# Interleaving q values and their squares per 32-row group, so that the q feature products take 64 columns of TensorE

## The chip, the cores and the metric

The kernel runs on one core of a Trainium2 chip. The metric is the device time of one execution in microseconds (us); lower is better. Five engines work side by side, each through its own instruction list in order: PE (TensorE, matrix products), ACT (ScalarE), DVE (VectorE), POOL (GpSimd) and SP (SyncE, which here issues most transfers). They wait for each other by semaphores alone.

## The reference, cut to what matters

One transformer layer on 16 batches of 512 tokens of 128 features: a linear attention with 16 heads of 8 features and 32 random features each, then a mixture of 8 experts. Both are modulated by rows that come from a condition vector. What the change touches is the feature map of q:

```python
def feature_map(x, orf):                       # x: q or k of one head, 8 features
    m, d_k = orf.shape                         # 32, 8
    proj = x @ orf.T / d_k ** 0.25
    norm = jnp.sum(x * x, axis=-1, keepdims=True) / (2.0 * math.sqrt(d_k))
    return (jnp.exp(proj - norm) + EPS) / math.sqrt(m)
q = feature_map(split(x @ Wq.T + bq), orf)
k = feature_map(split(x @ Wk.T + bk), orf)
kv = jnp.einsum('nlm,nld->nmd', k, v)
out = jnp.einsum('nlm,nmd->nld', q, concatenate([kv, ksum])); out = out[..., :-1] / out[..., -1:]
# x = x + ga * (out @ Wo.T + bo); LayerNorm, modulation, gate: the best expert of each token
# x = x + gb * (gelu(h @ W1[e] + b1[e]) @ W2[e] + b2[e])
```

## The kernel before, in words

The program has two stages. The attention stage goes through 16 passes, one for each batch of 512 tokens, numbered 0 to 15 here (`over_batches`, L91). While PE works on pass b, DVE, ACT and POOL still do the residual, the second LayerNorm, the choice of experts and the scatter of rows for passes b-1 and b-2. The expert stage then goes through 71 blocks of 128 tokens that were gathered by expert (L1285 on PE).

The order of the work is written out by hand, one list for each engine, in a function `batch` per engine. On PE (L1213) a pass is: k feature products (L1103, L1106), transposes of the second LayerNorm of pass b-2 (L1172), v projection (L1088), output projection of pass b-1 (L1164), gate (L1179), **q feature products** (L1116, L1119), a gate transpose (L1185), transposes of the next pass's input (L1075), the k-v product (L1133), the k projection of the next pass (L1083), the ranks of tokens within experts (L1194 to L1197, which wait for the one-hot `oh` of DVE), **the transpose of `kvT`** (L1140, which waits for DVE's `kvT`), the q projection of the next pass (L1083), and the attention products (L1148, L1152, L1155).

ACT (L585) makes exponentials of the k and q features (L570, L575), the modulated input `hT` of the next pass (L532), k and q values and squares of the next pass (L539, L543, L557, L561), and the reciprocal denominators by Ln and Exp (L608, L610). DVE's pass (L967) runs: LayerNorm statistics of pass b+3 (L674, in even passes followed by the moments of two passes), its half of the normalisation (L744), residual and second statistics (L805, L812), choice of experts (L823 to L834), `kvT` (L776), slots (L840 to L851), the copy `kveps` (L786), scale and shift of the second LayerNorm (L695, L706), and the division (L790 to L797), which ends in `oT`, what PE's output projection waits for.

A q feature is exp(orf.q - |q|^2/c). Rows of 128 partitions hold 16 heads of 8 q features. A group of 32 rows (4 heads) is multiplied with `feat_w` (32 x 128) into one PSUM bank, and the squares, in a tile of their own, with `norm_w` into the same bank on top. So there are eight products of 32 rows by 128 columns over 512 tokens, two to a bank, and the four groups lie in different rows of PE:

```python
for c in Q_ORDER:
    at = slice(c * CW, (c + 1) * CW)
    mm(QB[c][:, :], feat_w[at, :], qvals[at, :], start=True, stop=False)
for c in Q_ORDER:
    at = slice(c * CW, (c + 1) * CW)
    mm(QB[c][:, :], norm_w[at, :], qsqs[at, :], start=False, stop=True).then_inc(s_feat, 1)
```

SP (L325) loads x of pass b two passes behind its predecessor of the same parity, the modulation rows of passes 0 to 3 and, in one transfer, of passes 4 to 15, the first expert weights, the second expert weights, and copies gate rows into `pay` (`gate_rows`, L351) once the scatter of three passes ago has landed. POOL scatters the rows of pass b-2 in four indirect transfers (L458).

## Time and profile before

| | |
|---|---|
| median of 3 runs | 375.64 us (374.75 to 376.02) |
| the profiled execution | 376.72 us, of which 374.9 us is its span |
| PE | 353.6 us busy (94%), 4787 matmul instructions |
| DVE, ACT, POOL | 279.0, 270.2, 204.8 us busy |
| attention stage | to about 219 us, one pass every 12.87 us |
| expert stage | from about 219 us on |

The span is the time from the first to the last instruction of one execution; the device time of the same execution is 1.8 us longer. A row of the timeline gives start, duration, engine, line of the program, operation, output <- inputs, form, and in brackets the idle time of the engine ahead of it and what ended that.

### The profile page before, as it was taken

The page shows a single profiled execution, that of the slowest core. Times are in us where ns is not written, and L with a number is a line of the kernel's source. Part 1 is how long each engine was busy: PE and PEld are TensorE (multiplying, and loading weights), DVE is VectorE, ACT ScalarE, POOL GpSimd, SP SyncE. Part 2 cuts the span into 40 slices and gives each one's busy share as a digit, 9 for nine tenths or more (in the row PEclk, how much of TensorE's full clock was granted, in tenths as well). Part 3 has the DMA queues.
Part 4 walks back from the last instruction along what each step waited for, and adds up shares of the span by engine and source line. Part 5 has one row for each costly group of instructions (what it writes and reads, how often), then busy time and mean ns, then how long its engine had stood idle before and what let it go on. Part 6 is the DMA issues. An engine that isn't in the chain of part 4 may idle for free.

```text
span 374.9 us, 13628 instructions
## 1 busy us (share of the span) xinstructions
PE 353.6 (94%) x4787; PEld 272.7 (73%) x4787; DVE 279.0 (74%) x1124; ACT 270.2 (72%) x708; POOL 204.8 (55%) x228
## 2 busy tenths in 40 slices
PE   7799999999999999999999889999989999999990
PEld 6555765666566657656665549999989999999990
DVE  3726988898889889988878878887677765666660
ACT  2687898789778978987897646666656666666650
POOL 2141384675656747846754526646767554555552
PEclk9999999999999999999999969999999999999996
DMA  5577786522222222222222266444556656645200
GB/s 201 193 254 286 229 310 197 188 98 73 94 96 89 73 73 90 94 94 72 91 73 96 94 167 193 117 137 143 183 163 200 203 179 179 165 140 147 81 32 0
DMA packets 30785, 52.38 MB, mean 140 GB/s; under 512 B 4194, under 2 KB 22886, under 8 KB 30336
## 3 DMA queue, kind: packets, MB, share of 16 engines
q1 hardware_dynamic: 24352, 34.47, 30.8%
q0 software_dynamic: 6368, 17.05, 12.1%
q8 instruction: 40, 0.66, 0.7%
q14 instruction: 25, 0.20, 0.2%
HBM read 28.43 MB, written 19.34 MB: 127 GB/s over the span
## 4 chain that ended last, share of the span: by engine, by line
PE 69%; ACT 10%; DVE 4%; issue 4%; DMA 4%; SPq 4%; POOL 3%; DVEq 1%; POOLq 0%; ACTq 0%
PE ps_proj L1280 11%; PE ps_proj L1083 8%; PE ps_feat L1267 6%; PE ps_proj L1116 4%; ACT qf L575 4%; PE ps_feat L1103 4%; PE ps_kv L1155 4%; PE ps_den L1152 4%; PE ps_kv L1164 4%; PE ps_out L1088 3%; PE ps_proj L1119 3%; PE ps_feat L1106 3%; PE ps_den L1267 3%; ACT shared L532 3%; PE ps_kv L1267 3%
## 5 line engine op out<-in xcount | busy, mean ns | idle before, releaser
L496 POOL DMA_INDIRECT out<-kf,modb x71 | 70.3, 990 | 56.8 <-DVE kf L1009 49.9
L458 POOL DMA_INDIRECT experts_lists<-pay,slot x64 | 66.3, 1036 | 46.6 <-DVE slot L851 33.3
L1280 PE MATMUL ps_proj<-w2sb,qf 128*128 x568 | 74.9, 276 | 0.0
L1280 PEld LDWEIGHTS ps_proj<-w2sb,qf 128*128 128x128 f32 x568 | 68.9, 192 | 0.2 <-issue 0.2
L633 ACT ACTIVATE xT<-ps_out 128x128 f32<-128x128 f32 x71 | 19.7, 278 | 48.1 <-PE ps_out L1260 48.1
L1004 DVE TENSOR_TENSOR kf<-ps_proj,firsts_sb 128x128 f32<-128x128 f32 x71 | 20.7, 291 | 35.9 <-PE ps_proj L1280 23.7
L1267 PE MATMUL ps_feat<-xT,shared 128*128 128x128 f32 x288 | 40.2, 285 | 1.8 <-ACT xT L633 0.9
L641 ACT ACTIVATE qf<-ps_feat,shared 128x128 f32<-128x128 f32 x144 | 40.9, 375 | 0.0
L1267 PEld LDWEIGHTS ps_feat<-xT,shared 128*128 128x128 f32 x288 | 36.5, 199 | 3.3 <-issue 2.6
L437 POOL TENSOR_TENSOR rstd<-ve,mhalf 128x4 f32<-128x4 f32 x16 | 16.8, 1048 | 33.3 <-DVE ve L668 33.3
L1083 PE MATMUL ps_proj<-shared,wsb 128*128 128x512 f32 x62 | 33.3, 620 | 1.3 <-ACT shared L532 0.6
L575 ACT ACTIVATE qf<-ps_proj 128x512 f32<-128x512 f32 x32 | 17.4, 595 | 20.5 <-PE ps_feat L1119 20.5
L935 DVE COPY shared<-firsts_sb 128x516 f32 x71 | 30.5, 429 | 2.0 <-issue 1.8
L1103 PEld LDWEIGHTS ps_feat<-feat_w,shared 32*128 32x128 f32 x256 | 19.7, 186 | 14.0 <-ACT shared L543 14.0
L1103 PE MATMUL ps_feat<-feat_w,shared 32*128 32x128 f32 x256 | 26.7, 283 | 0.5 <-ACT shared L543 0.5
L1103 PE MATMUL ps_proj<-feat_w,shared 32*128 32x128 f32 x256 | 26.5, 283 | 0.0
L1106 PE MATMUL ps_feat<-csb,shared 32*128 32x128 f32 x256 | 25.1, 270 | 0.0
L1106 PE MATMUL ps_proj<-csb,shared 32*128 32x128 f32 x256 | 24.9, 270 | 0.0
L1007 DVE TENSOR_TENSOR kf<-kf,modb 128x128 f32<-128x128 f32 x71 | 20.9, 294 | 2.5
L1009 DVE TENSOR_TENSOR kf<-kf,modb 128x128 f32<-128x128 f32 x71 | 20.8, 293 | 2.4
L706 DVE SCALAR_TENSOR_TENSOR pay<-pay,rstd,modb 128x128 f32<-128x128 f32 x64 | 21.9, 405 | 0.5
L429 POOL TENSOR_TENSOR rstd<-ve,mhalf 128x8 f32<-128x8 f32 (+1 forms) x9 | 13.6, 1508 | 15.1 <-DVE ve L668 9.9
(185 smaller groups left out, 951.7 us busy)
## 6 DMA issues: line engine op xcount, KB each, us to landing
modb<-experts_lists SPq DMA_DIRECT2D x71, 196.0 KB, 2.6
xall<-in_x SPq DMA_DIRECT2D x16, 256.0 KB, 4.1
pay<-modb SPq DMA_DIRECT2D x16, 256.0 KB, 2.6
modb<-modulation_rows SPq DMA_DIRECT2D x1, 3072.0 KB, 12.3
firsts_sb<-in_firsts SPq DMA_DIRECT2D x1, 2576.0 KB, 11.1
experts_lists<-padding SPq DMA_DIRECT2D x9, 196.0 KB
out<-kf,modb POOLq DMA_INDIRECT x71, 2.7
modb<-modulation_rows SPq DMA_DIRECT2D x1, 1024.0 KB, 6.4
```

The lines of the kernel that those rows point to most:

```text
L458: g_.indirect_dma_start(out=lists, in_=pay[b.home][:, t, :], in_offset=None, out_offset=bass.IndirectOffsetOnAxis(ap=slot[b.home][:, t:t + ...
L496: g_.indirect_dma_start(out=rows_out, in_=yb[u], in_offset=None, out_offset=bass.IndirectOffsetOnAxis(ap=token, axis=0), bounds_check=last ...
L575: a.activation(qf[:, Q_ORDER[n], :], QB[Q_ORDER[n]][:, :], ACT.Exp).then_inc(s_exp, 1)
L641: ins = a.activation(g[k % R4][:, c * P:(c + 1) * P], HID[k % R4][:, c * P:(c + 1) * P], ACT.Gelu, bias=firsts_c[k % R4][:, WB1 + c:WB1 + ...
L706: ins = v.scalar_tensor_tensor(out=h2, in0=h2, scalar=rstd2[:, t:t + 1], in1=modb[:, b.v, SB, :], op0=ALU.mult, op1=ALU.add)
L935: v.tensor_copy(firsts_c[k % R4], firsts_sb[:, bass.ds(expert[k] * WB, WB2)]).then_inc(s_fc, 1)
L1007: v.tensor_tensor(y, y, xin[u][:, GT:GT + D], ALU.mult).then_inc(s_yst, 1)
L1083: mm((bank or PJ[i])[:, :], wsb[:, i * P:(i + 1) * P], hT[:], start=True, stop=True).then_inc(s_proj, 1)
L1103: mm(QB[c][:, tokens], kvals[at, tokens], feat_w[at, :], start=True, stop=False)
L1106: ins = mm(QB[c][:, tokens], ksqs[at, tokens], norm_w[at, :], start=False, stop=True)
L1267: ins = mm(HID[u % R4][:, c * P:(c + 1) * P], firsts_c[u % R4][:, c * P:(c + 1) * P], xT[u % 2][:], start=True, stop=True)
L1280: ins = mm(Y[u % 2][:, 0:D], g[u % R4][:, c * P:(c + 1) * P], w2sb[:, bass.ds(e * DFF + c * D, D)], start=(c == 0), stop=(c == FC - 1))
```

## The change

`mix_q` on SP: once q values (then their squares) of a pass are there, four transfers from SBUF to SBUF put them into a tile `qmix` with two halves. In half n, rows of parity n of each group hold q values, rows of the other parity squares. The columns of the q weight matrix are permuted on the host to fit, so that half n of a group holds two of its four heads, values and squares. A weight tile `feat_q` (made once by DVE) has the matching rows of orf and of the norm. The eight products are now one per group and half, 32 rows by 64 columns, each complete by itself, and the two halves of a group write partitions 0 to 63 and 64 to 127 of one bank:

```diff
 def q_features(b, first=False):
-    pe.wait_ge(s_qsq, b.v + 1)
-    pe.wait_ge(s_exp, 2 * NC * b.v + NC)
-    for c in Q_ORDER:
-        at = slice(c * CW, (c + 1) * CW)
-        mm(QB[c][:, :], feat_w[at, :], qvals[at, :], start=True, stop=False)
-    for c in Q_ORDER:
-        at = slice(c * CW, (c + 1) * CW)
-        mm(QB[c][:, :], norm_w[at, :], qsqs[at, :], start=False, stop=True).then_inc(s_feat, 1)
+    pe.wait_ge(s_qmix, 64 * (b.v + 1))
+    if first:
+        pe.wait_ge(s_modr, 1)
+        pe.wait_ge(s_fq, 1)
+        pe.wait_ge(s_exp, 2)
+    else:
+        pe.wait_ge(s_exp, 2 * NC * b.v + NC)
+    bank = QB0 if first else QB
+    for c in Q_ORDER:
+        at = slice(c * CW, (c + 1) * CW)
+        for n in range(2):
+            ins = mm(bank[c][n * HP:(n + 1) * HP, :], feat_q[at, n, :], qmix[at, n, :],
+                     start=True, stop=True)
+        ins.then_inc(s_feat, 1)
...
+def mix_q(v):
+    sp.wait_ge(s_qst, v + 1)
+    for n in range(2):
+        sp.dma_start(qmix[n::2, n, :], qvals[n::2, :]).then_inc(s_qmix, 16)
+    sp.wait_ge(s_qsq, v + 1)
+    for n in range(2):
+        sp.dma_start(qmix[1 - n::2, n, :], qsqs[n::2, :]).then_inc(s_qmix, 16)
...
-load_rows(EARLY_ROWS, B, s_mbl)
-sp.dma_start(firsts_sb[:], firsts).then_inc(s_w1, 16)
-sp.dma_start(w2sb[:, :].rearrange("p (e c d) -> p e c d", e=E, c=FC),
-             w2.rearrange("e (c p) d -> p e c d", p=P)).then_inc(s_w2, 16)
+mix_q(0)
+sp.wait_ge(s_mrow, 16)
+load_rows(0, EARLY_ROWS, s_mb)
...
+for v in range(1, B):
+    mix_q(v)
+    if v + EARLY_ROWS + 1 < B:
+        load_x_behind(v + EARLY_ROWS + 1)
+    if v <= (B - EARLY_ROWS) // LATE_ROWS:
+        late_rows(v - 1)
...
+    if 2 <= v < 2 + E:
+        load_firsts(v - 2)
+    if v >= HOMES:
...
+        gate_rows(v)
+    if 5 <= v < 5 + E:
+        load_w2(v - 5)
...
 copy_xT(0, 0)
+a.preload_act_table_set("gelu_and_others")
...
-nc = bacc.Bacc("TRN2", target_bir_lowering=False, num_devices=1)
+nc = bacc.Bacc("TRN2", target_bir_lowering=False, num_devices=1, dynamic_dma_scratch_size=4096)
```

The other parts: the rows of passes 4 to 15 come in four pieces, and both sets of expert weights in eight (one per expert), one piece after each `mix_q`; the waits for them follow. In pass 0 alone the q products go to the banks of `ps_den` and `ps_gate` in place of `ps_proj`, so they wait for two k exponentials, not four (`QB0`). ACT's table for gelu is loaded by hand right after the first transposed block of the expert stage was copied. The scratch for POOL's transfer descriptors shrinks to 4096 bytes per partition.

On PE, in the middle of the attention stage (a pass from 3 on; `ps_proj` and `ps_feat` are two banks each), before:

```order
L1179 MATMUL ps_gate<-h2T,wsb 32x128 x3
L1116 MATMUL ps_proj<-qvals,feat_w 128x512 [waits features_ready,q_squares_ready]
L1116 MATMUL ps_proj<-qvals,feat_w 128x512
L1116 MATMUL ps_feat<-qvals,feat_w 128x512 x2
L1119 MATMUL ps_proj<-qsqs,csb 128x512 x2
L1119 MATMUL ps_feat<-qsqs,csb 128x512 x2
L1185 MATMUL ps_gate<-csb,lgT 128x128 [waits gateT_ready]
```

The same place on PE in the changed program:

```order
L1225 MATMUL ps_gate<-h2T,wsb 32x128 x3
L1161 MATMUL ps_proj<-qmix,feat_q 64x512 [waits features_ready,q_mix_ready]
L1161 MATMUL ps_proj<-qmix,feat_q 64x512 x3
L1161 MATMUL ps_feat<-qmix,feat_q 64x512 x4
L1231 MATMUL ps_gate<-csb,lgT 128x128 [waits gateT_ready]
```

Eight products stay eight, each with 64 output partitions in place of 128, and the wait for ACT's squares has become one for the transfers. On SP, at the start, after the loads of x for passes 2 and 3, before:

```order
L348 DMA modulation_rows<-modrow 16x512 [waits mod_rows_ready]
L343 DMA modb<-modulation_rows 128x2048 [waits mod_rows_out]
L329 DMA xall<-in_x 128x512 [waits x_in_even]
L329 DMA xall<-in_x 128x512 [waits x_in_odd]
L355 DMA pay<-modb 128x4x128 [waits pool_setup,mod_rows_in]
L355 DMA pay<-modb 128x4x128 x2
```

And in the changed program:

```order
L356 DMA modulation_rows<-modrow 16x512 [waits mod_rows_ready]
L361 DMA qmix<-qvals 64x512 [waits q_values_ready]
L361 DMA qmix<-qvals 64x512
L364 DMA qmix<-qsqs 64x512 [waits q_squares_ready]
L364 DMA qmix<-qsqs 64x512
L351 DMA modb<-modulation_rows 128x2048 [waits mod_rows_out]
L337 DMA xall<-in_x 128x512 [waits x_in_even]
L370 DMA pay<-modb 128x4x128 [waits pool_setup,mod_rows_in]
L370 DMA pay<-modb 128x4x128 x2
L337 DMA xall<-in_x 128x512 [waits x_in_odd]
L361 DMA qmix<-qvals 64x512 [waits q_values_ready]
```

The four transfers of pass 0 now stand ahead of the load of the early modulation rows, and the three gate row copies and one load of x ahead of the transfers of pass 1.

## Rows read from the trace of the kernel before

**Rows 1.** Page, part 1: busy time, share of the span, instructions of each engine.
```profile
PE 353.6 (94%) x4787; PEld 272.7 (73%) x4787; DVE 279.0 (74%) x1124; ACT 270.2 (72%) x708; POOL 204.8 (55%) x228
```
**Rows 2.** Windows: stretch, length, busy time of PE, PEld, DVE, ACT, POOL; clock; DMA.
```profile
106.00:132.00 26.00, 25.76 (x443) 16.32 (x441) 22.85 (x99) 22.07 (x46) 16.81 (x19) 1.00 0.24 84
210.00:226.00 16.00, 11.89 (x144) 7.08 (x145) 12.54 (x53) 8.42 (x21) 5.41 (x7) 0.79 0.54 154
```
**Rows 3.** Timeline of PE: end of pass 6, then pass 7.
```profile
98.96 0.31 PE L1140 MATMUL ps_den<-csb,kvT 128*128 128x128 f32 x1
...
106.94 0.70 PE L1116 MATMUL ps_proj<-qvals,feat_w 32*128 32x512 f32 x2
...
107.88 0.62 PE L1119 MATMUL ps_proj<-qsqs,csb 32*128 32x512 f32 x2
...
108.31 0.62 PE L1119 MATMUL ps_proj<-qsqs,csb 32*128 32x512 f32 x2
...
111.83 0.31 PE L1140 MATMUL ps_den<-csb,kvT 128*128 128x128 f32 x1
...
113.07 1.05 PE L1152 MATMUL ps_den<-qf,kvm 128*32 128x512 f32 x8
```
**Rows 4.** Timeline of ACT: pass 7.
```profile
108.93 1.08 ACT L575 ACTIVATE qf<-ps_proj 128x512 f32<-128x512 f32 x2 [1.22 <-PE ps_feat L1119]
...
115.76 0.61 ACT L561 ACTIVATE qsqs<-qvals 128x512 f32<-128x512 f32 x1
```
**Rows 5.** Timeline of DVE: passes 6 and 7.
```profile
96.92 0.18 DVE L823 TENSOR_TENSOR lg<-ps_gate,rsb 128x32 f32<-128x32 f32 x1
...
98.14 0.48 DVE L776 SCALAR_TENSOR_TENSOR kvT<-ps_kv,csb 128x64 f32<-128x64 f32 x2
99.15 0.21 DVE L840 TENSOR_REDUCE ohsum<-oh 128x8 f32<-128x32 bf16 x1 [0.53 <-PE ps_gate L1197]
...
109.24 0.19 DVE L823 TENSOR_TENSOR lg<-ps_gate,rsb 128x32 f32<-128x32 f32 x1 [0.27 <-PE ps_gate L1185]
...
110.75 0.48 DVE L776 SCALAR_TENSOR_TENSOR kvT<-ps_kv,csb 128x64 f32<-128x64 f32 x2 [0.20 <-PE ps_kv L1133]
```
**Rows 6.** Timeline of SP at the start: one issue takes this long.
```profile
2.59 0.43 SPq L329 DMA_DIRECT2D xall<-in_x  x1
```
**Rows 7.** DMA issues, whole span: transfer, count, KB each, median us from issue to landing.
```profile
modb<-modulation_rows SPq DMA_DIRECT2D x1, 1024.0 KB, 6.4
...
modulation_rows<-modrow SPq DMA_DIRECT2D x1, 32.0 KB, 1.6
```
**Rows 8.** DMA issues between 36 and 38 us.
```profile
xall<-in_x SPq DMA_DIRECT2D x2, 256.0 KB, 2.5
```
**Rows 9.** DMA issues between 109.4 and 109.6 us.
```profile
pay<-modb SPq DMA_DIRECT2D x1, 256.0 KB, 4.3
```
**Rows 10.** DMA queues between 95 and 200 us: packets, MB, share of 16 engines.
```profile
q8 instruction: 15, 0.25, 1.0%
```
**Rows 11.** Timeline, all engines: pass 0.
```profile
13.94 0.63 ACT L561 ACTIVATE qsqs<-qvals 128x512 f32<-128x512 f32 x1
...
17.68 0.70 PE L1116 MATMUL ps_proj<-qvals,feat_w 32*128 32x512 f32 x2 [1.14 <-ACT kf L570]
```
**Rows 12.** Timelines of POOL and ACT: what follows the early modulation rows.
```profile
19.76 1.64 POOL L429 TENSOR_TENSOR rstd<-ve,mhalf 128x8 f32<-128x8 f32 x1 [5.16 <-DMA modb<-modulation_rows]
...
26.84 0.86 ACT L526 ACTIVATE shared<-xall,shift,rstd 128x128 f32<-128x128 f32 x2
```
**Rows 13.** Timeline of PE: last pass and the first blocks.
```profile
212.90 1.12 PE L1133 MATMUL ps_kv<-kf,v 128*32 128x65 f32 x64 [0.44 <-DVE pay L805]
...
222.94 1.76 PE L1267 MATMUL ps_feat<-xT,shared 128*128 128x128 f32 x8 [0.46 <-ACT xT L633]
...
225.56 1.13 PE L1267 MATMUL ps_den<-xT,shared 128*128 128x128 f32 x8 [0.75 <-ACT xT L633]
```
**Rows 14.** Timeline of ACT: the same place.
```profile
222.81 1.28 ACT L641 ACT_TABLE_LOAD   x1
```

More of the change, by code:

```diff
@@ L76 @@
 R_BO, R_GB = 0, D
-R_END = R_GB + E
+R_ORFQ = R_GB + E
+R_NORMQ = R_ORFQ + P
+R_END = R_NORMQ + P
 class Batch:
@@ L162, in build @@
         qsqs = sb("qsqs", [P, L])
+        qmix = sb("qmix", [P, 2, L])
         kf = sb("kf", [P, LT, NC, 2, HP + 1])
@@ L360, in load_x_behind, with late_rows, load_firsts, load_w2 @@
                 load_x(b, b % 2)
+            def late_rows(piece):
+                if piece:
+                    sp.wait_ge(s_mbl, 16 * piece)
+                lo = EARLY_ROWS + LATE_ROWS * piece
+                load_rows(lo, lo + LATE_ROWS, s_mbl)
+            def load_firsts(e):
+                sp.dma_start(firsts_sb[:, e * WB:(e + 1) * WB], firsts[:, e * WB:(e + 1) * WB]).then_inc(s_w1, 16)
+            def load_w2(e):
+                sp.dma_start(w2sb[:, e * DFF:(e + 1) * DFF].rearrange("p (c d) -> p c d", c=FC),
+                             w2[e].rearrange("(c p) d -> p c d", p=P)).then_inc(s_w2, 16)
@@ L371, in _ @@
-            for b in range(EARLY_ROWS + 4, B):
-                load_x_behind(b)
-            sp.dma_start(firsts_sb[:], firsts).then_inc(s_w1, 16)
-            sp.wait_ge(s_pset, 3 + HOMES)
-            sp.dma_start(lists[PADROW:PADROW + P, :], padding[:]).then_inc(s_pad, 16)
-            sp.wait_ge(s_mbl, 16)
-            gate_rows(HOMES)
-            sp.dma_start(w2sb[:, :].rearrange("p (e c d) -> p e c d", e=E, c=FC),
-                         w2.rearrange("e (c p) d -> p e c d", p=P)).then_inc(s_w2, 16)
+            load_x_behind(EARLY_ROWS + 1)
@@ L387, in load_block @@
                 sp.dma_start(xin[u], lists[bass.ds(row, P), :]).then_inc(s_xin[u], 16)
-            for v in range(HOMES + 1, B):
-                gate_rows(v)
             for v in range(KNOWN - HOMES, KNOWN):
@@ L465, in batch @@
                     pool.wait_ge(s_mb, 16)
-                if b.v == EARLY_ROWS:
-                    pool.wait_ge(s_mbl, 16)
+                if b.v >= EARLY_ROWS and (b.v - EARLY_ROWS) % LATE_ROWS == 0:
+                    pool.wait_ge(s_mbl, 16 * ((b.v - EARLY_ROWS) // LATE_ROWS + 1))
                 if not first:
@@ L571, in k_feature, with q_feature @@
                     .then_inc(s_exp, 1)
-            def q_feature(b, n):
+            def q_feature(b, n, first=False):
                 act.wait_ge(s_feat, 2 * NC * b.v + NC + n + 1)
-                a.activation(qf[:, Q_ORDER[n], :], QB[Q_ORDER[n]][:, :], ACT.Exp).then_inc(s_exp, 1)
+                c = Q_ORDER[n]
+                a.activation(qf[:, c, :], (QB0 if first else QB)[c][:, :], ACT.Exp).then_inc(s_exp, 1)
             def h2T_copy(b):
@@ L594, in batch @@
                 v_values(b)
-                q_feature(b, 0)
-                q_feature(b, 1)
+                q_feature(b, 0, first)
+                q_feature(b, 1, first)
                 if not last:
                     modulate(b + 1)
-                q_feature(b, 2)
-                q_feature(b, 3)
+                q_feature(b, 2, first)
+                q_feature(b, 3, first)
                 kvm_copy(b)
@@ L972, in batch @@
                     dve.wait_ge(s_mb, 16)
-                if b.v == EARLY_ROWS + 1:
-                    dve.wait_ge(s_mbl, 16)
+                if b.v > EARLY_ROWS and (b.v - 1 - EARLY_ROWS) % LATE_ROWS == 0:
+                    dve.wait_ge(s_mbl, 16 * ((b.v - 1 - EARLY_ROWS) // LATE_ROWS + 1))
                 eps_values(b)
@@ L993, in _ @@
                 .then_inc(s_bo, 1)
+            v.scalar_tensor_tensor(out=feat_q[:, :, :], in0=rsb[:, R_ORFQ:R_ORFQ + P].rearrange("p (n m) -> p n m", n=2),
+                                   scalar=float(DH ** -0.25),
+                                   in1=rsb[:, R_NORMQ:R_NORMQ + P].rearrange("p (n m) -> p n m", n=2),
+                                   op0=ALU.mult, op1=ALU.add).then_inc(s_fq, 1)
             normalise1(start + 1)
@@ L1136, in kv_product, with kv_transpose @@
                 ins.then_inc(s_kv, 1)
-            def kv_transpose(b):
+            def kv_transpose(b, first=False):
                 pe.wait_ge(s_kvT, b.v + 1)
+                if first:
+                    pe.wait_ge(s_exp, NC + 1)
                 tr(G[:, 0:P], kvT[:], ident).then_inc(s_kvt, 1)
@@ L1236, in batch @@
                     rank(b + -2, first=third)
-                kv_transpose(b)
+                kv_transpose(b, first)
                 if not last:
@@ L1369 @@
     rows = np.concatenate([a(L0_attn_bo), a(L0_ffn_gate_b)])
-    rows = np.ascontiguousarray(np.broadcast_to(rows, (P, R_END)))
+    rows = np.concatenate([np.broadcast_to(rows, (P, R_ORFQ)), np.zeros((P, 2 * P), np.float32)], axis=1)
+    source = np.zeros(P, np.int64)
+    for c in range(NC):
+        for n in range(2):
+            for i in range(CW // 2):
+                value, square = c * CW + 2 * i + n, c * CW + 2 * i + 1 - n
+                j, dim = i // DH, i % DH
+                source[value] = (4 * c + 2 * n + j) * DH + dim
+                rows[value, R_ORFQ + n * HP + j * M:R_ORFQ + n * HP + (j + 1) * M] = a(L0_attn_orf)[:, dim]
+                rows[square, R_NORMQ + n * HP + j * M:R_NORMQ + n * HP + (j + 1) * M] = -1.0 / (2.0 * DH ** 0.5)
+    w[:, W_Q:W_Q + P] = w[:, W_Q:W_Q + P][:, source]
+    w[:, W_BIAS + 1] = w[source, W_BIAS + 1]
     firsts = np.zeros((P, E, WB), np.float32)
```

20 lines of the change are left out of this document (12 added, 8 removed).

## The prediction

> **What bounds the kernel now.** I began with the page's busy times: PE is busy 94% of the span, DVE 74%, ACT 72% [rows 1]. Then the windows, stage by stage: in two passes of the attention stage PE is busy 25.76 of 26 us, DVE 22.85, ACT 22.07 [rows 2]. Then the timelines of a middle pass. PE transposes `kvT` at 98.96 and again at 111.83 [rows 3]: a pass takes 12.87 us. I measure everything from that transpose, called K, since ACT's work on the next q values starts behind it. PE has no gap worth naming, so PE sets the pass; but the reader should see how little room DVE has. In pass 7 DVE waits twice ahead of `kvT` (0.27 and 0.20 us). In pass 6, where it also works out moments, it goes from the choice of experts to `kvT` without a wait, and its only idle time, 0.53 us, comes behind [rows 5]. So an even pass is bounded twice.
>
> **The products (the main gain).** Before, the first wave of q products starts at 106.94 and the last two waves at 107.88 and 108.31, 0.43 apart; ACT's exponential starts at 108.93, 1.99 after the start, having idled 1.22 [rows 3, 4]. There are four waves, and each holds one matmul of each of the four groups (the rows shown are those of two): the trace has two matmuls for each product, once for values and once for squares. After, each of eight products has its two matmuls in a tile of PE of its own (4 groups of rows x 2 halves of columns). If all eight run at once there are two waves: 2 x 0.43 = 0.86 less. No row shows row groups and column halves mixed. The lower bound is 0: the halves of a group take turns. The upper bound is 0.86. I take 0.86, because groups of 32 rows run at once in this very place, and four column groups do in the attention products: eight matmuls of 512 columns in 1.05 us [rows 3].
>
> How much of 0.86 arrives at the next K depends on DVE. In pass 7 its two waits are PE's, 0.47 in all. Without them `kvT` would start at 110.28 and end at 110.76; some 0.08 later (my estimate for the hop to PE) K could come at 110.84, 0.99 earlier than it does. 0.86 fits. In pass 6 `kvT` ends at 98.62, K is at 98.96: only 0.34 - 0.08 = 0.26 can be gained, as nothing ahead of it on DVE waits for PE. DVE's own start of the round hangs on K of the pass before, through `oT`, so the rest does not add up over passes. Moments come in passes 2, 4, ... 12 (six times 0.26 = 1.6). Passes 3, 5, ... 13 and 14, where DVE has less to do, gain 0.86 each: 7 x 0.86 = 6.0. Pass 15 gains nothing: its k-v product already waits 0.44 for DVE's residual [rows 13], and PE would only wait longer.
>
> **The transfers (what has to hide).** ACT's squares end at 115.76 + 0.61 = 116.37; PE reaches the next q products one pass after 106.94, at 119.81. So 3.44 us are there, and that stretch holds no q product, so it stays when the pass shrinks. SP issues two transfers for the squares; those for the values go out ahead of them and cost nothing. I take 0.05 to start (my estimate) and 0.43 between two issues, as one load's issue took [rows 6]. A transfer of 64 rows of 2 KB stands between a 32 KB one (1.6 us to landing, [rows 7]) and a 256 KB one with the same 2 KB rows (2.5 us, [rows 8]). I take 2.5: landing at 116.85 + 2.5 = 119.35, 0.46 ahead of PE. Cost: nothing, with 0.46 us as the cover. The high bound is 4.3 us, what one gate row copy took [rows 9]; it would make the products 1.34 late. I think such cases meet an instruction fetch, which comes 15 times in 105 us [rows 10], every 7.0 us; the trace does not prove it. With about 1.5 us exposed in each of 16 passes that is 3.4 passes, late by 0 to 1.3, and part of it falls in even passes, where PE has room. I charge 1.0 in all, between 0 and 4.
>
> Here a rule of the Trainium skill speaks against the change. Two transfers of 256 KB that SP issued close together both landed in 2.5 us [rows 8], so a second one costs little more than its issue. The page "DMA: Bandwidth & Descriptors", section "Rules for kernel authors", says of two transfers to disjoint partition halves not to bother, as they serialize, and to use one transfer over 128 partitions; taken to the letter, the second half would land a whole transfer later, and the sum would come to about 386 (rival 2). The row disagrees with that reading, and by the row I keep the 0.46 us of cover, and 367.8.
>
> **Pass 0.** Squares end at 14.57 [rows 11]; the last transfer is issued near 15.05 and lands near 17.55, as the products started at 17.68, behind all four k exponentials. The new banks only help if the transfers are in time. The gain is 0.86 + 0.1, or less than nothing if the first instruction fetches collide; I take 0.5 (bounds -0.7 and 1.1). **Pass 1.** There PE has no gate and no transposes ahead of the q products, and the transfers stand in SP's queue behind three gate row copies and a load of x (1 MB). I take 0.45 of the 0.86 (bounds -0.4 and 0.86). The early modulation rows are now issued behind the four transfers, at about 15.5 in place of 13.3 (19.7 less the 6.4 they take, [rows 7]): POOL's power at 19.76 starts some 2.2 later and ends near 23.9; ACT takes its result at 26.84 [rows 12], or 1 us sooner now: hidden, with 2 us left. What is queued behind them (the gate rows) has a pass to spare.
>
> **The seam.** ACT loads its table for 1.28 us between two pieces of work [rows 14], and PE waits 0.75 for the copy of the third block, against 0.46 for the second, where no table is in the way [rows 13]. Loaded earlier, in ACT's idle time, that is 0.75 - 0.46 = 0.3. The clock stands at 0.79 of full in that stretch [rows 2], half speed for part of it after PE's waits; if PE waits longer in pass 15, it could fall sooner. I enter 0 (bounds -1.5 and 1.5).
>
> **Loads in pieces, scratch.** x, expert weights and late rows are all there passes before their use, as before, and each piece is issued behind the pass's `qmix` transfers, so it cannot delay those. 0. The smaller scratch could make POOL wait for room; POOL is busy 55% [rows 1]. 0.
>
> **Sum.** 6.0 + 1.6 + 0.5 + 0.45 + 0.3 - 1.0 = 7.9, off the profiled execution's 376.72 (its span and 1.8 around it): 368.9. The median of the runs shown, 375.64, is 1.1 below that execution, so I forecast 367.8.
>
> **Rivals.**
> 1. The column halves do not run at once. For: no row shows that mixture. Against: both kinds of tile run at once by themselves. With three waves the gain is 0.43: 7 x 0.43 + 1.6 and about 0.7 for the rest, less 0.5: some 371. With four waves, 0: about 375.
> 2. **Slower.** The two halves of the squares follow each other, each in full. Landing is then 0.05 + 2 x 2.5 = 5.05 after the squares, 1.6 late in every pass, more than the 0.86 won: 14 passes x 0.75 = 10 more, about 386. The point that decides is a landing 3.44 + 0.86 = 4.3 after the squares; past it the change loses. Against it: the two loads that landed in 2.5 [rows 8]. This is the case that the cited rule describes.
> 3. Between the two: the second half lands 0.4 to 0.8 late in most passes, as scatters and loads share the engines: 371 to 375.
> 4. DVE does not hold the even passes back, as its waits hide more than I see, and nothing lands late: 14 x 0.86 + 1.3 = 13.3 less, 362 to 363.
>
> **How the numbers follow.** Forecast (365.5 to 370.5) 0.62; rival 1 0.14 (0.09 with three waves, 0.05 with four); rival 2 0.09; rival 3 0.09; rival 4 0.06. The range reaches from 363.5 to 373.5: it leaves out rival 2, four waves, a third of rival 3 and half of rival 4, about 0.2. A difference of 0.3%, 1.1 us, is about what a measurement of this kernel can tell from no change. Faster: 0.62 + 0.06 + 0.09 + 0.08 = 0.85. Same: four waves and the end of rival 3, 0.06. Slower: rival 2, 0.09.
>
> **What would show it.** In the changed profile: q products from start to ACT's exponential in 1.13 us, two waves; the wait for `qmix` below 0.1 us in most passes, and 1 us in a few; passes of about 12.0 us (odd) and 12.6 (even), with PE waiting for `kvT` in the even ones; K of pass 14 about 8 us earlier; the third block's wait near 0.46. The prediction is wrong if the products still take four waves, if PE waits for `qmix` in every pass, or if even passes shrink as much as odd ones.

## Result, and the profile after

The changed kernel takes 365.12 us in the median (363.44 to 366.42, 9 runs) against 375.79 for the kernel before (374.75 to 377.63, 10 runs): ratio 0.9705, interval 0.968 to 0.9729, 10.7 us faster. Measured once more beside later experiments it took 366.32, ratio 0.9734 (0.9697 to 0.9771). The forecast was 367.8 in 363.5 to 373.5. The time lies in the range, but one of its two large gains was not in the sum: 4.16 us at the very end of the program, from the smaller scratch. The case that I had called likeliest, 365.5 to 370.5, lies just above the median. In the experiments medians take in slow runs and ratios do not, and of the profiled executions that of experiment 10 alone (369.15 us) is a slow one.

PE's timeline of pass 7, in answer to [rows 3]:

```profile
99.24 0.33 PE L1186 MATMUL ps_den<-csb,kvT 128*128 128x128 f32 x1
...
107.25 0.66 PE L1161 MATMUL ps_proj<-qmix,feat_q 32*64 32x512 f32 x4
107.28 0.66 PE L1161 MATMUL ps_feat<-qmix,feat_q 32*64 32x512 f32 x4
107.70 0.64 PE L1161 MATMUL ps_proj<-qmix,feat_q 32*64 32x512 f32 x4
107.75 0.61 PE L1161 MATMUL ps_feat<-qmix,feat_q 32*64 32x512 f32 x4
...
111.25 0.31 PE L1186 MATMUL ps_den<-csb,kvT 128*128 128x128 f32 x1
```

and ACT's, in answer to [rows 4]:

```profile
108.36 1.08 ACT L608 ACTIVATE qf<-ps_proj 128x512 f32<-128x512 f32 x2 [0.36 <-PE ps_feat L1161]
```

There are two waves, each of eight matmuls that start together, 0.45 apart; from the first to the exponential it is 1.11 us (1.99 before). The pass takes 111.25 - 99.24 = 12.01. The same subtraction for every pass, in this execution:

| pass | 1 | 2 | 3 | 4 | 5 | 6 | 7 | 8 | 9 | 10 | 11 | 12 | 13 | 14 | 15 |
|---|---|---|---|---|---|---|---|---|---|---|---|---|---|---|---|
| before | 12.22 | 12.83 | 12.87 | 12.87 | 12.87 | 12.87 | 12.87 | 12.87 | 12.87 | 12.87 | 12.87 | 12.87 | 12.98 | 12.87 | 13.27 |
| after | 11.33 | 12.47 | 12.36 | 12.57 | 11.99 | 13.03 | 12.02 | 12.53 | 12.02 | 12.62 | 12.02 | 12.53 | 12.02 | 12.17 | 13.36 |

What PE waited for in passes 1 to 14 (line, what it waited for: us in total, times, longest):

```profile
PE ps_proj L1161 <- DMA qmix<-qsqs: 2.1, 5, 0.6
PE ps_kv L1210 <- DVE oT L831: 0.7, 3, 0.3
PE ps_gate L1240 <- DVE oh L868: 0.3, 1, 0.3
PE ps_proj L1121 <- ACT shared L564: 0.2, 1, 0.2
```

All five waits for `qmix` lie in even passes (4, 8, 10, 12, 14). In an even pass VectorE sets the end. In pass 8 it goes into `kvT` without a wait, ends it at 123.25 + 0.48 = 123.73, and K follows at 123.78:

```profile
123.25 0.48 DVE L810 SCALAR_TENSOR_TENSOR kvT<-ps_kv,csb 128x64 f32<-128x64 f32 x2
```

Pass 0 is another matter:

```profile
20.29 0.65 PE L1161 MATMUL ps_den<-qmix,feat_q 32*64 32x512 f32 x2 [2.25 <-DMA qmix<-qsqs]
```

There the products wait 2.25 us for the squares and start 7.89 after the first projection; before, 6.78.

The end of the program is where the trace surprised me. The last store of GpSimd in the timeline, under the line with the span:

```profile
core 0 of [0], span 366.0 us
...
362.44 0.98 POOL L528 DMA_INDIRECT out<-kf,modb  x1 [0.30 <-issue]
```

From its start to the end of the span it is 3.6 us; in the profile before the last store starts at 367.19 in a span of 374.9, 7.7. The trace has a record of GpSimd's `DRAIN`, the last instruction of its list that takes time; the record begins 0.9 ahead of that of the last store and runs nearly to the end of the span (start, duration, end):

```
before  GpSimd DRAIN  366.27  8.42  374.69
after   GpSimd DRAIN  361.52  4.26  365.78
```

**The account of this execution** (376.72 before, 367.81 after, 8.9 less): the first projection comes 1.50 later (12.40, 10.90), with PE's granted clock at half (1.2 of 2.4 GHz) from 7.78 to 11.20; from there to the first transpose K it is 13.08 in place of 11.53, 1.55 lost; passes 1 to 14 gain 7.9, pass 15 loses 0.1; from the last K to the drain it is 151.0 in both; the drain gains 4.16. The sum is 8.9.

### The profile page after: what moved, and what is told of

It is laid out like the page before. It is cut to its first block, busy times and chain, and to the rows that moved or that the text cites. A ratio compares the mean times of both kernels' runs of the same rounds, so it can differ in the third digit from the quotient of the medians.

```text
span 366.0 us, 13714 instructions
## 1 busy us (share of the span) xinstructions
PE 343.1 (94%) x4787; PEld 264.7 (72%) x4787; DVE 278.5 (76%) x1125; ACT 270.6 (74%) x708; POOL 203.7 (56%) x228
## 4 chain that ended last, share of the span: by engine, by line
PE 51%; DVE 16%; ACT 10%; DMA 7%; issue 7%; SPq 5%; POOL 3%; DVEq 1%; POOLq 0%; ACTq 0%
PE ps_proj L1326 11%; PE ps_feat L1313 7%; PE ps_proj L1121 6%; DMA qmix<-qsqs 3%; PE ps_den L1313 3%; ACT qf L608 3%; PE ps_proj L1161 3%; PE ps_kv L1313 3%; ACT shared L564 2%; PE ps_kv L1210 2%; PE ps_kv L1201 2%; PE ps_den L1198 2%; DVE pay L740 2%; PE ps_feat L1141 2%; POOL out L528 2%
## 5 line engine op out<-in xcount | busy, mean ns | idle before, releaser
L490 POOL DMA_INDIRECT experts_lists<-pay,slot x64 | 65.0, 1015 | 40.5 <-DVE slot L885 24.8
L608 ACT ACTIVATE qf<-ps_proj 128x512 f32<-128x512 f32 x30 | 16.3, 594 | 7.8 <-PE ps_feat L1161 7.8
```

Source lines behind the costliest of these rows:

```text
L490: g_.indirect_dma_start(out=lists, in_=pay[b.home][:, t, :], in_offset=None, out_offset=bass.IndirectOffsetOnAxis(ap=slot[b.home][:, t:t + ...
L608: a.activation(qf[:, c, :], (QB0 if first else QB)[c][:, :], ACT.Exp).then_inc(s_exp, 1)
```

## Experiments

Each kernel was timed in five rounds beside the kernel before. In the table "to K0" is the time from the first projection to the first transpose, "K0 to K15" that of the fifteen passes, "drain" GpSimd's `DRAIN`, all from the profiled execution.

| kernel | median us | ratio to before (95%) | to K0 | K0 to K15 | drain |
|---|---|---|---|---|---|
| before | 375.79 | 1 | 11.53 | 192.84 | 8.42 |
| after | 365.12 | 0.9705 (0.968-0.9729) | 13.08 | 185.03 | 4.26 |
| after, again | 366.32 | 0.9734 (0.9697-0.9771) | 13.03 | 186.31 | 4.26 |
| scratch alone | 371.94 | 0.9886 (0.9843-0.9929) | 11.53 | 193.15 | 4.26 |
| seam and scratch back | 369.64 | 0.9823 (0.9774-0.9873) | 11.91 | 184.93 | 8.42 |
| old products | 370.55 | 0.9849 (0.9813-0.9886) | 10.55 | 193.17 | 4.25 |
| no wait for the mix | 363.68 | 0.9664 (0.9627-0.9701) | 11.58 | 184.79 | 4.25 |
| short moments | 362.93 | 0.9665 (0.9627-0.9704) | 13.06 | 184.10 | 4.26 |
| first pass plain | 365.0 | 0.9676 (0.9628-0.9724) | 10.55 | 187.15 | 4.25 |
| scratch of 2048 | 365.81 | 0.9714 (0.966-0.9768) | 11.61 | 185.05 | 3.31 |
| whole loads | 373.14 | 0.9935 (0.99-0.9969) | 11.99 | 193.15 | 4.26 |
| squares earlier | 367.76 | 0.9805 (0.9774-0.9837) | 13.52 | 188.40 | 4.26 |
| both | 365.07 | 0.9727 (0.9691-0.9763) | 10.55 | 188.97 | 3.31 |
| loads wait | 364.21 | 0.9665 (0.9626-0.9704) | 10.55 | 187.94 | 3.32 |

**1. The scratch alone**, on the kernel before:

```diff
-    nc = bacc.Bacc("TRN2", target_bir_lowering=False, num_devices=1)
+    nc = bacc.Bacc("TRN2", target_bir_lowering=False, num_devices=1, dynamic_dma_scratch_size=4096)
```

> The kernel before with a descriptor scratch of 4096 bytes and nothing else. Theory 1 (the scratch sets how long GpSimd drains at the end): the drain that ends the program takes 4.3 us in place of 8.4, nothing ahead of it moves, and the time falls by 4.1 us, from 375.8 to 371.6. Theory 2 (the prediction's: the scratch does nothing, the shorter drain comes from the other transfers of the change): drain 8.4, time 375.8 within 0.3%.

371.94, against 371.6 by theory 1. The last store in its timeline, with the span:

```profile
core 0 of [0], span 370.6 us
...
367.02 0.98 POOL L496 DMA_INDIRECT out<-kf,modb  x1 [0.30 <-issue]
```

It starts 0.17 from where it stood before, and 3.6 us are left behind it. The passes are as before (K0 to K15 193.15). So the drain goes with the scratch, and with nothing else in the change.

**2. Seam and scratch back**, on the changed kernel:

```diff
-            a.preload_act_table_set("gelu_and_others")
-    nc = bacc.Bacc("TRN2", target_bir_lowering=False, num_devices=1, dynamic_dma_scratch_size=4096)
+    nc = bacc.Bacc("TRN2", target_bir_lowering=False, num_devices=1)
```

> The changed kernel with the scratch and the table load of the seam as they were before. Theory 1 (scratch 4.1, seam 0.3): 365.1 + 4.4 = 369.5 us; the drain at the end takes 8.4, the third expert block waits 0.75 again in place of 0.46. Theory 2 (neither matters for the time): 365.1 within 0.3%, drain 4.3.

369.64, drain 8.42: theory 1 to 0.1 us. PE's third block here:

```profile
217.34 1.13 PE L1312 MATMUL ps_den<-xT,shared 128*128 128x128 f32 x8 [1.39 <-ACT xT L666]
```

and in the changed kernel:

```profile
220.52 1.13 PE L1313 MATMUL ps_den<-xT,shared 128*128 128x128 f32 x8 [0.46 <-ACT xT L666]
```

With the early table load the wait is 0.46, as forecast. Without it the table cost 0.9 here and 0.3 in the kernel before [rows 13], where the blocks around ran at half clock and came later anyway. The time that the seam is worth lies within the noise of the medians.

**3. Old products**: interleaving and 64-column products undone, the rest kept.

```diff
-                pe.wait_ge(s_qmix, 64 * (b.v + 1))
+                pe.wait_ge(s_qsq, b.v + 1)
...
                 for c in Q_ORDER:
                     at = slice(c * CW, (c + 1) * CW)
-                    for n in range(2):
-                        ins = mm(bank[c][n * HP:(n + 1) * HP, :], feat_q[at, n, :], qmix[at, n, :],
-                                 start=True, stop=True)
-                    ins.then_inc(s_feat, 1)
+                    mm(bank[c][:, :], feat_w[at, :], qvals[at, :], start=True, stop=False)
+                for c in Q_ORDER:
+                    at = slice(c * CW, (c + 1) * CW)
+                    mm(bank[c][:, :], norm_w[at, :], qsqs[at, :], start=False, stop=True).then_inc(s_feat, 1)
```

> The changed kernel with the q products of before, two of 128 columns to a block of 32 rows, from values and squares as they lie, without the interleaving transfers; loads in pieces, first chain, seam and scratch stay changed. Theory 1 (the products carry the gain of the passes): products to first exp 1.99 us again, odd passes 12.9 and even ones 12.8 from transpose to transpose, so passes 2 to 14 lose 7 x 0.86 + 6 x 0.26 = 7.6 us, and pass 0 gains about 1 us, since it waits for no transfer: some 371.7 us. Theory 2 (the loads in pieces and the first chain gave the gain): passes stay at 12.0 and 12.5, 364 to 365 us.

370.55, and in PE's and ACT's timelines the four waves of before:

```profile
92.62 0.70 PE L1157 MATMUL ps_proj<-qvals,feat_w 32*128 32x512 f32 x2
...
93.16 0.59 PE L1157 MATMUL ps_proj<-qvals,feat_w 32*128 32x512 f32 x2
...
93.59 0.59 PE L1160 MATMUL ps_proj<-qsqs,csb 32*128 32x512 f32 x2
...
94.02 0.59 PE L1160 MATMUL ps_proj<-qsqs,csb 32*128 32x512 f32 x2
```

```profile
94.64 1.08 ACT L606 ACTIVATE qf<-ps_proj 128x512 f32<-128x512 f32 x2 [1.11 <-PE ps_feat L1160]
```

The fifteen passes take 193.17 again, as in the kernel before: the products carry all that the passes gained, pieces and order of the loads none. And K0 comes 0.98 sooner than before. The q products of pass 0 start 15.89 - 10.10 = 5.79 after the first projection, against 6.78, and their wait for the k exponentials is 0.16 in place of 1.14 [rows 11]:

```profile
15.89 0.66 PE L1157 MATMUL ps_den<-qvals,feat_w 32*128 32x512 f32 x1 [0.16 <-ACT kf L600]
```

That is what the new banks were made for; the banks alone were not tried on the kernel before. In the eight executions with transfers in pass 0 the same stretch takes 11.58 to 13.52. So the change gives pass 0 about a microsecond and takes more than that back.

**4. No wait for the mix**: two buffers, each pass but the first multiplies those of the pass before (its attention then uses the q features of the pass before). The wait for a pass's own transfers moves to the q projection behind them, and the profile shows no wait of PE there.

```diff
-                pe.wait_ge(s_qmix, 64 * (b.v + 1))
+                pe.wait_ge(s_qmix, 64 * max(b.v, 1))
...
-                        ins = mm(bank[c][n * HP:(n + 1) * HP, :], feat_q[at, n, :], qmix[at, n, :],
+                        ins = mm(bank[c][n * HP:(n + 1) * HP, :], feat_q[at, n, :], qmix[max(b.v - 1, 0) % 2][at, n, :],
```

> The changed kernel with two interleaved buffers: every pass but the first multiplies the interleaved values of the pass before, so it never waits for its own transfers (the attention of a pass then uses the q features of the pass before it). Theory 1 (the late transfers, 0.2 to 0.6 us in even passes and 0.5 in pass 15, lie beside VectorE's longer chain of those passes): even passes stay at 12.5 us and the time falls by 0.5 us at most, to 364.6 to 365.1. Theory 2 (the lateness is paid as it is seen, as the term of -1.0 in the sum): the time falls by 1.5 to 2.6 us, to 362.5 to 363.6, and even passes shorten by 0.2 to 0.6 each.

The passes say theory 1: K0 to K15 is 184.79, 0.24 under the first execution of the changed kernel, and even passes stay at 12.5 (12.47, 12.52, 13.03, 12.52, 12.61, 12.53). The median, 363.68, lies below what theory 1 gave, where theory 2 stood; but its interval meets that of the changed kernel, and the trace shows no passes that would pay for it; from the last K to the drain, where the edit changes nothing, this execution was 1.6 shorter. Against the second execution of the changed kernel it is 1.5: there pass 4 waited 1.6 us, more than VectorE's chain covers, and took 13.50. So late transfers cost between 0.2 and 1.5 us, from one execution to the next.

**5. Short moments**: the statistics of x read 16 columns of 128 from the third batch on.

```diff
-                    ins = v.bn_stats(st1[:, slot * LT + t, :], ln_row(b, 0, t))
+                    ins = v.bn_stats(st1[:, slot * LT + t, :], ln_row(b, 0, t) if b.v < 2 else ln_row(b, 0, t)[:, 0:16])
```

> The changed kernel whose statistics of x read 16 of the 128 columns from the third batch on, so that VectorE has about 1.2 us less to do in a pair of passes (the output then rests on other statistics). Theory 1 (in even passes VectorE's chain from statistics to kvT sets the end): even passes fall from 12.5 to 12.0 us from transpose to transpose, six of them, so 365.1 - 3 = 362 us, and the wait for kvT goes. Theory 2 (the late transfers hold the even passes, 0.2 to 0.6 us each): even passes stay above 12.3, 364 to 365 us, and PE waits for the interleaved squares as before.

Neither theory alone. K in PE's timeline:

```profile
34.37 0.27 PE L1186 MATMUL ps_den<-csb,kvT 128*128 128x128 f32 x1
46.35 0.33 PE L1186 MATMUL ps_den<-csb,kvT 128*128 128x128 f32 x1
...
67.58 0.66 PE L1161 MATMUL ps_proj<-qmix,feat_q 32*64 32x512 f32 x4 [1.30 <-DMA qmix<-qsqs]
71.59 0.31 PE L1186 MATMUL ps_den<-csb,kvT 128*128 128x128 f32 x1
```

Pass 2 falls from 12.47 to 11.98 and pass 6 from 13.03 to 12.52, by the half microsecond that VectorE was given: there it set the end. In passes 4 and 10 the squares come 1.30 and 0.93 late, and each K stands 4.01 behind the first product (71.59 - 67.58), as in an odd pass: now the transfers set it, 13.23 and 12.84. An even pass has two bounds within half a microsecond, and lifting one finds the other. The six even passes together gain 0.56, not 3. The median, 362.93, is near theory 1's, but its interval meets that of the changed kernel.

**6. First pass plain**: pass 0 alone from values and squares as they lie, no transfer for it.

```diff
-            mix_q(0)
...
                 if first:
+                    pe.wait_ge(s_qsq, 1)
...
+                    for c in Q_ORDER:
+                        at = slice(c * CW, (c + 1) * CW)
+                        mm(QB0[c][:, :], feat_0[at, :], qvals[at, :], start=True, stop=False)
+                    for c in Q_ORDER:
+                        at = slice(c * CW, (c + 1) * CW)
+                        mm(QB0[c][:, :], rsb[at, R_NORM0:R_NORM0 + P], qsqs[at, :], start=False, stop=True)\
+                            .then_inc(s_feat, 1)
+                    return
```

> The changed kernel whose first pass alone takes its q products from values and squares as they lie (two of 128 columns, as before the change), with a third block of weights in the rows; no transfer is made for pass 0, so the modulation rows start to load at once. Theory 1 (the wait of 2.0 to 2.4 us for the first transfers is on the path): products to exp 1.99 in place of 1.12, but no wait; the first transpose comes 1.3 us earlier after the first projection (10.6 us, as with the old products, in place of 11.6 to 11.9), 363.8 us. Theory 2 (another wait takes its place, the rows for GpSimd or the start itself): no change, 365.1 within 0.3%.

The start is theory 1's. The median, 365.0, does not tell the two apart: its interval (0.9628 to 0.9724, or 361.6 to 365.2 us) holds both forecasts. K0 comes 10.55 after the first projection, 1.0 to 3.0 sooner than in the executions with transfers there; but K0 to K15 takes 187.15:

```profile
66.41 0.66 PE L1171 MATMUL ps_proj<-qmix,feat_q 32*64 32x512 f32 x4 [1.39 <-DMA qmix<-qsqs]
```

Pass 4 waits 1.39, and passes 7, 8, 10, 11, 12 and 14 wait 0.4 to 0.8. In this execution that loses the gain at the start. Whether the edit makes those transfers late is not shown: in the second execution of the changed kernel pass 4 waits 1.56.

**7. Scratch of 2048**, one number in the changed kernel (`dynamic_dma_scratch_size=2048`).

> The changed kernel with a descriptor scratch of 2048 bytes in place of 4096. Theory 1 (the drain at the end grows in a straight line with the scratch, 4.16 us for 12288 bytes): the drain takes 4.26 - 0.69 = 3.6 us, 364.4 us in all. Theory 2 (the smaller ring makes GpSimd wait for room at each indirect transfer): scatters and stores take longer than 1 us each, and the blocks of the expert stage come more than 1.90 us apart: slower by several us. Theory 3 (a floor is reached): as with 4096.

The drain falls to 3.31, by 0.95, more than the 0.69 of theory 1's line. But its record begins later here, 0.63 ahead of the last store's in place of 0.92:

```profile
core 0 of [0], span 360.8 us
...
357.92 0.98 POOL L528 DMA_INDIRECT out<-kf,modb  x1 [0.30 <-issue]
```

From the start of the last store to the end of the span it is 2.9 us, against 3.6 with 4096 bytes and 7.7 with the default. So 0.7 arrives in the time, and that is theory 1's. Stores take 997 ns each (994 with 4096): no wait for room. The median, 365.81, does not show 0.7 us in its interval.

**8. Whole loads**: late rows, first and second expert weights in one transfer each, where their first pieces were.

```diff
-                if v <= (B - EARLY_ROWS) // LATE_ROWS:
-                    late_rows(v - 1)
+                if v == 1:
+                    load_rows(EARLY_ROWS, B, s_mbl)
...
-                if 2 <= v < 2 + E:
-                    load_firsts(v - 2)
+                if v == 2:
+                    sp.dma_start(firsts_sb[:], firsts).then_inc(s_w1, 16)
...
-                if 5 <= v < 5 + E:
-                    load_w2(v - 5)
+                if v == 5:
+                    sp.dma_start(w2sb[:, :].rearrange("p (e c d) -> p e c d", e=E, c=FC),
+                                 w2.rearrange("e (c p) d -> p e c d", p=P)).then_inc(s_w2, 16)
```

> The changed kernel with the late modulation rows (12 rows, 3 MB broadcast), the first expert weights (2.6 MB) and the second (2.1 MB) each in one transfer again, issued where their first pieces were. Theory 1 (transfers behind a long one wait for it): the interleaved values of two to four passes land up to 10 us late, K to K of those passes grows to 15 us and more, 375 to 390 us in all. Theory 2 (short transfers pass a long one at a share of the engines): waits of 1 to 2 us in four to six passes, 368 to 371 us. Theory 3 (the prediction's zero for the pieces, taken at its word): 365.1 within 0.3%.

373.14, 8 us slower than with pieces. SP's issues and PE's products of pass 6:

```profile
83.55 0.80 SPq L415 DMA_DIRECT2D w2sb<-in_w  x1
86.57 4.93 SPq L361 DMA_DIRECT2D qmix<-qvals  x2
91.55 1.37 SPq L364 DMA_DIRECT2D qmix<-qsqs  x1
```

```profile
97.51 1.13 PE L1162 MATMUL ps_proj<-qmix,feat_q 32*64 32x512 f32 x4 [5.35 <-DMA qmix<-qsqs]
```

The two issues of the values take 4.93 us in place of 1.1, and the squares can only follow. The median lies between the two theories' ranges; the mechanism is theory 1's, but for one load of the three: the second weights, issued 3 us ahead of a pass's transfers. Pass 6 takes 20.11, and behind the wait PE's granted clock is at half from 96.2 to 103.0 (its matmuls take 1.13 in place of 0.66). The other two went out right behind a pass's transfers; passes 2 to 4 are 0.6 longer together.

**9. Squares earlier**: between logarithm and exponential of the normaliser.

```diff
+                if not last:
+                    q_squares(b + 1)
                 act.wait_ge(s_denp, b.v + 1)
                 a.activation(rden[:], den[:], ACT.Exp, scale=-1.0).then_inc(s_rden, 1)
-                if not last:
-                    q_squares(b + 1)
```

> The changed kernel with the squares of q computed between the logarithm and the exponential of the normaliser, 0.55 to 0.7 us earlier on ScalarE; rden then comes 0.55 later, and VectorE took it up 0.55 us after it was ready. Theory 1 (the lateness is the squares' own, and VectorE has that slack): the products start 7.98 us after a transpose in all passes in place of 8.1 to 8.55, even passes stay at 12.5 (VectorE), so transpose 0 to transpose 15 gains 0.2 us at most: 364.9 to 365.1. Theory 2 (rden becomes late for VectorE): even passes grow to 12.6 to 13, 366 to 368 us.

Theory 2. VectorE's timeline in an odd pass:

```profile
102.69 0.76 DVE L824 SCALAR_TENSOR_TENSOR ps_den<-ps_den,kveps,rden 128x512 f32<-128x512 f32 x1 [0.32 <-ACT rden L645]
```

VectorE had 0.2 us of slack there, not 0.55: most even passes grow to 12.9, odd ones to 12.24, and pass 4 is still late by 0.42.

**10. Both**: first pass plain, squares earlier, scratch of 2048.

> The changed kernel with the first pass from values and squares as they lie, the squares of q before the exponential of the normaliser, and a scratch of 2048. Theory 1 (each keeps its own gain once the lateness that the first pass's version met in passes 4, 7, 8, 11 and 14 is gone): first transpose 10.55 us after the first projection, transpose 0 to 15 184.8 us, drain 3.3: 1.3 + 0.2 + 0.95 under the changed kernel, 362.7 us. Theory 2 (the lateness of the first pass's version comes from what is moving on the transfer engines, not from the squares' place): transpose 0 to 15 again above 186.5, 364.2 us or more.

365.07, no better than the changed kernel: K0 to K15 is where theory 2 had it, but mostly because the passes pay what experiment 9 paid; the transfers stay late in passes 4, 8, 12 and 14 (0.67 at most).

**11. After, again.**

> The changed kernel once more, beside the two above on the same chip. All theories: 365.1 us within 0.5%; transpose 0 to 15 185.0 us, waits for the interleaved squares in pass 0 and in even passes only, drain 4.26. A start without a stretch at half clock should bring the first transpose 11.6 to 11.9 us behind the first projection in place of 13.1.

Passes 3 and 7 waited too (0.4 and 0.3), so "even passes only" was wrong, and pass 4 waited 1.56; the first K came 13.03 behind the first projection, again with a stretch at half clock.

**12. Loads wait**: first pass plain, scratch of 2048, and a pass's loads issued once its `qmix` is there.

```diff
                 mix_q(v)
+                sp.wait_ge(s_qmix, 64 * v)
                 if v + EARLY_ROWS + 1 < B:
                     load_x_behind(v + EARLY_ROWS + 1)
```

> The version with the first pass from values and squares as they lie and a scratch of 2048, in which the loads of a pass (x, late modulation rows, expert weights) are issued only when the interleaved values and squares of that pass have landed; squares in the place of the change. Theory 1 (the squares are late because x, 256 KB, and the pieces behind it, up to 768 KB, share the transfer engines with them): the products start 7.98 to 8.1 us after the transpose in every pass, transpose 0 to 15 takes 184.8 us, first transpose 10.55 us behind the first projection, drain 3.3: 362.5 us. Theory 2 (the squares take that long by themselves, or a late load of x or of rows makes another engine wait): transpose 0 to 15 stays above 186 us, 364 us or more.

Theory 2 for the cause: K0 to K15 is 187.94, and passes 4 and 10 wait 1.26 and 1.19 although x now goes out behind; passes 1, 5 and 8 wait 0.67 to 0.87 too. SP around the products of pass 10:

```profile
134.23 0.62 SPq L372 DMA_DIRECT2D pay<-modb  x1
134.90 0.63 SPq L390 DMA_DIRECT2D w2sb<-in_w  x1
136.10 1.14 SPq L363 DMA_DIRECT2D qmix<-qvals  x2
137.86 2.34 SPq L366 DMA_DIRECT2D qmix<-qsqs  x2
```

The gate copy waits for a scatter, the weight piece behind it in SP's queue waits with it, and both go out 1 to 2 us ahead of the values; the two issues of the squares take 2.34 in place of 1.1. But that pair does not tell late passes from others. Pass 4 has no weight piece ahead of it, and in the changed kernel the gate copy goes out 5.4 us ahead of the squares in pass 9, which does not wait (122.94 and 128.37), and 5.6 ahead in pass 10, which does (134.76 and 140.37). What does tell them apart, in nearly all cases, is an instruction fetch. Here are the DMA queues of this run in the 3.4 us behind the squares' end, in pass 4 (62.3 to 65.7 us; queue, packets, MB, share of the 16 engines):

```profile
q0 software_dynamic: 64, 0.20, 15.9%
q8 instruction: 1, 0.02, 1.7%
```

and in pass 10 (137.8 to 141.2):

```profile
q0 software_dynamic: 92, 0.25, 19.3%
q8 instruction: 1, 0.02, 2.6%
```

In pass 9 (125.8 to 129.2), without a wait, queue q8 has no packet. In the first execution of the changed kernel such a packet comes there in passes 4, 8, 10 and 12, and all four wait; of the other ten, 14 alone does (0.22). In the seven executions with the squares in their place (after, after again, experiments 2, 5, 6, 7 and 12), passes 1 to 14, PE waits 0.2 us or more in 31 of 35 passes with such a packet and in 9 of 63 without one. Pass 1 has one in experiment 12 alone, and waits there alone. No run moved a fetch, so this points to the cause and does not show it by an experiment. 364.21 is the lowest median of a kernel that computes the whole reference, but its interval (0.9626 to 0.9704) meets that of the changed kernel, so it is not shown to be better.

## Why the prediction held, and where it did not

- **The products, +6.0 and +1.6.** Two waves, 1.11 us to the exponential: as forecast. Passes 3, 5, ... 13 and 14 gained 5.6 and the even ones 1.4; most odd passes 0.85 and most even ones 0.25 to 0.36. Two passes fell short: 3 (0.51) and 6 (-0.16), both because VectorE lost half a microsecond there (last section). That VectorE bounds the even passes is shown by experiments 4 and 5, passes 2 and 6 above all. Rival 4, which denied it, had 362 to 363: the measured median lies between it and the forecast, but not by its way.
- **Pass 1, +0.45.** It gained 0.89, all of the products' share.
- **Late transfers, -1.0 (0 to -4).** 0.2 to 1.5 by the two executions. The first execution's waits all fell in even passes, where VectorE's chain covers up to half a microsecond (not in 14, which has no moments). The cause that I suspected, an instruction fetch, has the rows behind it: a wait in 31 of 35 passes with a fetch, in 9 of 63 without (experiment 12). No run tested it, and the nine others have another cause, which stays open.
- **Rival 2** and the rule behind it. Had the halves of the squares followed each other in full, every pass would have waited 1.6 us by the prediction's sum. PE waited in five of passes 1 to 14, 0.64 at most (eight and 1.56 in the second execution). The Trainium skill's page "DMA: Bandwidth & Descriptors", section "Rules for kernel authors", says that the halves share the same engines and serialize. At 128 KB each they were there in time in the other passes, so here a second half does not cost a whole transfer.
- **Pass 0, +0.5 (-0.7 to 1.1).** Wrong in sign: from first projection to K0 0.05 to 0.46 longer at full clock, and 1.5 to 2.0 with the half-clock stretch that four of eight executions had there. With the old products the banks gave 0.98 (experiment 3), where the prediction had 0.1 for an earlier start. The transfers, which I had landing 3.0 us after the squares (14.57 to 17.55), were there 4.2 after them in the changed profile (16.07 to 20.29). So the lead of the banks was lost, and more. SP's and ACT's timelines show why:

```profile
15.44 2.10 SPq L361 DMA_DIRECT2D qmix<-qvals  x2
17.58 1.24 SPq L364 DMA_DIRECT2D qmix<-qsqs  x2
```

```profile
15.44 0.63 ACT L593 ACTIVATE qsqs<-qvals 128x512 f32<-128x512 f32 x1
```

In pass 0 the squares end 0.63 after the values are there, while SP is still issuing the values, which takes 2.10 in place of 1.1. So the squares go out 1.51 after their end, not 0.05; from there to the products it is 2.71, near the 0.43 + 2.5 that I had. In all eight executions with these transfers that last stretch is 2.71 or 2.72, while the delay of the issue runs from 1.31 to 1.93 and PE's wait from 2.05 to 2.67 with it. The step that failed there is "those for the values go out ahead of them and cost nothing". It holds in a middle pass (pass 4: values out at 64.45, squares at 66.22, 0.02 after their end), where a late product is a matter of the transfer. Why two issues take 2.1 us here was not tested.
- **Loads in pieces, 0.** Right against the kernel before (experiment 3), but not by my reason: a piece behind a gate copy does come out ahead of the next pass's transfers. Beside the interleaving, the pieces are worth 8 us (experiment 8).
- **Seam, +0.3.** The wait fell as forecast, to 0.46, but from the last K to the drain it is 151.0 before and after, so the 0.3 does not show in the time.
- **Scratch, 0: the step that failed.** 4.16 us. I asked only whether a smaller scratch could make GpSimd wait for room while it runs, and took the end of the span as given, though the profile of the kernel before ends with 7.7 us from the start of the last store. With the scratch of before, the changed kernel would take about 365.1 + 4.2 = 369.3; experiment 2, without the early table load too, took 369.6. Both lie in my likeliest case, 1.5 and 1.8 above its forecast. So the median came out 2.7 below the forecast by a gain that the sum did not hold: that part is luck.

## What to carry to other kernels

Read what lies between the last piece of work and the end of the span, as one reads any other stage; here it was 2% of the time and one number's worth. When two transfers go out through one queue, ask how far apart their inputs become ready: the second waits for the first one's issue. When a transfer is put into a loop whose bound has half a microsecond of slack, what matters is what else is on the engines when it goes out, instruction fetches and the queues of all engines that issue, and that is read from the rows of the DMA queues at that time, in passes that wait and in passes that do not. Where two engines bound alternate passes, an improvement counts in full only in those that the improved engine bounds alone.

## What the runs showed of the hardware

**The drain of GpSimd.** With default, 4096 and 2048 bytes of scratch for its transfers' descriptors the program's last drain took 8.42, 4.26 and 3.31 us, the same to 0.01 in each kernel with that size; from the start of the last store to the end of the span it is 7.7, 3.6 and 2.9.

**VectorE beside GpSimd.** In passes 3 and 6 VectorE began its scaling of `pay` some 0.3 us later behind K than in passes 4, 5, 7 and 8 of the same execution, and ended it half a microsecond later. Pass 3, and pass 7 for comparison, of the changed kernel (VectorE's timeline):

```profile
52.26 1.68 DVE L740 SCALAR_TENSOR_TENSOR pay<-pay,rstd,modb 128x128 f32<-128x128 f32 x4
...
102.00 1.38 DVE L740 SCALAR_TENSOR_TENSOR pay<-pay,rstd,modb 128x128 f32<-128x128 f32 x4
```

and GpSimd's:

```profile
53.32 0.47 POOL L477 TENSOR_TENSOR wo<-wsb,modb 128x128 f32<-128x128 f32 x1
...
103.20 0.48 POOL L477 TENSOR_TENSOR wo<-wsb,modb 128x128 f32<-128x128 f32 x1
```

A piece alone takes 0.35. In pass 3 two of the four take longer, 0.58 and 0.60, in pass 7 only the last, 0.58; in both passes the long ones stand where `wo` starts (53.32 and 103.20), and the last one overlaps it. The Trainium skill's page "SBUF — State Buffer", section "SBUF: two separate sides", says that a VectorE instruction with two inputs in SBUF and a GpSimd one that reads SBUF lock each other out. The rows agree in part: in other passes, 8 among them, one piece takes 0.65 and ends 0.03 before `wo` starts. No experiment took it apart, so the cause of the lost half microsecond stays open.

**A wait at the start and the clock.** Behind pass 0's wait of 2.0 to 2.7 us for the squares, four of eight profiled executions show PE's granted clock at half (1.2 of 2.4 GHz) for a stretch (columns: window, us, busy time of each engine, granted clock, DMA share, GB/s):

```profile
21.40:25.00 3.60, 3.60 (x71) 2.83 (x70) 0.48 (x2) 2.79 (x5) 1.24 (x1) 0.53 0.60 237
```

and four do not, as the one with the scratch of 2048:

```profile
18.00:22.20 4.20, 3.80 (x87) 2.13 (x88) 0.48 (x2) 2.73 (x5) 0.35 (x1) 1.00 0.87 316
```

The kernels without that wait (before, scratch alone, old products, first pass plain, both, loads wait) have none there. Between the two kinds of execution lie 1.0 to 1.9 us from projection to K0; I take this to be part of why runs of the changed kernel differ by 3 us. The rest of the program differs too: from the last K to the drain the profiled executions other than that of experiment 10 take 149.0 (experiment 9) to 152.4 us (experiment 3), and the cause is open. So a few tenths of a microsecond at the seam cannot be read from medians.
